# The causal mask of a second attention: on GpSimd after the exponential, or on TensorE before it

### What does this kernel compute?

```python
def _L0_ffn_ref(x, n1_w, n2_w, wq, wk, wv, wo, qn_w, kn_w, gate_w, ...):
    B, T, C = x.shape                     # 4, 256, 128
    h = _rms(x, n1_w)
    q = _rms(heads(wq), qn_w)             # 16 heads of 8
    k = _rms(heads(wk), kn_w)
    v = heads(wv)
    scores = jnp.einsum('bhqd,bhkd->bhqk', q, k) * HD ** (-0.5)
    causal = jnp.tril(jnp.ones((T, T), bool))
    scores = jnp.where(causal[None, None], scores, -jnp.inf)
    attn = jax.nn.softmax(scores, axis=-1)
    ao = jnp.einsum('bhqk,bhkd->bhqd', attn, v).transpose(0, 2, 1, 3).reshape(B, T, C) @ wo.T
    ao = ao.at[:, :, :M].set(0.0)
    x = x + ao
    ...                                   # gate and four experts
```

### What was edited?

For batches 1 to 3, chunks 0 and 1 have no mask products any more; the last score product of the second and the fourth bank signals `qk2_chunk`. In their place POOL passes over the weights that the exponential has written, in place, and writes zero where the key is later than the query: four instructions per batch, two on 128x512 elements (chunk 0) and two on 128x1024 (chunk 1). The first half of `values2` waits for all four. Batch 0 and chunk 2 of every batch are as before.

```diff
+            def causal(b):
+                for n in range(2):
+                    for i in range(2):
+                        pool.wait_ge(s["pair_act"], PAIR["s", b, n, i][2])
+                        exps = pb[2 * (0, 2)[n] + i].rearrange("p (a q) -> p a q", a=(4, 8)[n])[:, :, 0:P]
+                        pool.affine_select(out=exps, in_=exps, compare_op=ALU.is_ge, fill=0.0, base=0,
+                                           pattern=[[0, (4, 8)[n]], [1, P]], channel_multiplier=-1).then_inc(s["masked"], 1)
...
             normalised(3)
+            causal(1)
             rstd_of_y(3)
             rstd_of_x2(3)
+            causal(2)
 
             for h in range(2):
                 rstd(sum_sq[:], rms_eps, ve_rms[:], rs_rms[:], s["f_stat"], s["f_rstd"], s["f_var"], h)
@@
                 pool.tensor_tensor(quarter(x, h), quarter(x, h), quarter(x2, h), ALU.add).then_inc(s["xs_ready"], 1)
 
+                if h == 0:
+                    causal(3)
                 pool.wait_ge(s["gates"], 20 * h + 6)
...
+                on_pool = b > 0 and n < 2
                 for i, j in enumerate(heads):
                     for r in range(4):
                         rows_ = slice(32 * r, 32 * (r + 1))
-                        mm(bank[r][:, wide * i:wide * (i + 1)], k[rows_, j, first:first + P], q[rows_, j, first:S],
-                           start=(i == 0), stop=False, skip_group_check=True)
+                        last = mm(bank[r][:, wide * i:wide * (i + 1)], k[rows_, j, first:first + P], q[rows_, j, first:S],
+                                  start=(i == 0), stop=(on_pool and i == len(heads) - 1), skip_group_check=True)
+                        if on_pool and i == len(heads) - 1 and r % 2:
+                            last.then_inc(s["qk2_chunk"], 1)
+                if on_pool:
+                    return
...
             def values2(b, g):
                 pe.wait_ge(s["pair_act"], PAIR["s", b, 1 + g, 1][2])
+                if b and g == 0:
+                    pe.wait_ge(s["masked"], 4 * b)
```

More of the change, by code:

```diff
@@ L270, in adaln_ffn @@
             v2_zeroed v2_cleared sq_x_ready s64_raw newton
-            operands_zeroed ops_turned pair_act pair_dve qk2_chunk pv2_done o2_evac o2_turned rz2_ready ao_turned
+            operands_zeroed masked ops_turned pair_act pair_dve qk2_chunk pv2_done o2_evac o2_turned rz2_ready ao_turned
             aoT_ready wo_done x3_done
```

### Where does the old version spend its time?

One profiled execution on the slowest core, in us unless ns is written; L12 is line 12 of the kernel. 1 busy time (PEld: TensorE's weight loads), 2 busy tenths in 40 slices (PEclk: granted clock), 3 DMA queues, 4 the chain that ended last, 5 costly groups with the idle time before them and its releaser, 6 DMA issues.

```text
span 245.3 us, 4844 instructions
## 1 busy us (share of the span) xinstructions
PE 214.3 (87%) x1970; PEld 148.1 (60%) x1970; DVE 147.3 (60%) x318; ACT 118.0 (48%) x174; POOL 86.4 (35%) x108
## 2 busy tenths in 40 slices
PE   0288798488999989999998799988988999999995
PEld 0154354442544536634965666766766899898885
DVE  1998778818259099499674393563742556337524
ACT  0307498679275472277116257537648542314140
POOL 3705949991200095294164145110304003012000
PEclk9999999999999999999999999999999999999999
DMA  6910056000000702400800700000000000000000
GB/s 203 420 42 0 0 136 214 4 1 0 3 1 5 171 3 79 98 0 5 170 4 13 164 3 0 3 0 3 3 1 3 0 3 0 21 3 23 21 0 21
DMA packets 5909, 11.31 MB, mean 46 GB/s; under 512 B 800, under 2 KB 4976, under 8 KB 5120
## 3 DMA queue, kind: packets, MB, share of 16 engines
q1 hardware_dynamic: 5888, 11.01, 15.7%
HBM read 10.38 MB, written 0.63 MB: 45 GB/s over the span
## 4 chain that ended last, share of the span: by engine, by line
PE 71%; DVE 12%; ACT 9%; POOL 3%; issue 3%; DMA 2%; DVEq 0%; ACTq 0%
PE banks L1568 14%; PE banks L1313 9%; PE banks L1280 8%; PE banks L1341 6%; PE banks L1333 5%; PE banks L1425 5%; PE banks L1208 3%; ACT probs L587 3%; PE banks L1606 3%; PE banks L1620 3%; ACT probs L628 3%; PE banks L1429 2%; PE banks L1371 2%; PE banks L1449 2%; DMA x<-in_x 2%
## 5 line engine op out<-in xcount | busy, mean ns | idle before, releaser
L930 DVE TENSOR_TENSOR probs<-probs,eb 128x1024 f32<-128x1024 f32 x24 | 31.2, 1344 | 6.5 <-ACT probs L587 6.5
L628 ACT ACTIVATE probs<-banks,shift 128x1024 f32<-128x1024 f32 x24 | 25.7, 1111 | 12.8 <-PE banks L1429 12.8
L1280 PE MATMUL banks<-qt,kT 64*128 64x512 f32 x96 | 25.7, 634 | 3.0 <-ACT probs L587 2.6
L587 ACT ACTIVATE probs<-banks,key_shift 128x1024 f32<-128x1024 f32 x24 | 25.8, 1111 | 5.1 <-PE banks L1333 3.4
L392 POOL TENSOR_TENSOR qin<-qss,minus_half 128x16 f32<-128x16 f32 x8 | 23.1, 2903 | 6.7 <-DVE qss L759 6.6
L1313 PE MATMUL banks<-probs,kvt 128*64 128x512 f32 (+1 forms) x128 | 23.3, 496 | 0.0
L422 POOL TENSOR_TENSOR o_raw<-o_raw,spread 128x256 f32<-128x256 f32 x16 | 15.2, 983 | 23.2 <-DMA spread<-softmax_inverse_sums 23.2
L1208 PE MATMUL banks<-wa,on 128*128 128x512 f32 x32 | 16.4, 638 | 1.2 <-DVE spread L765 1.2
L1568 PE MATMUL banks<-keys_space,wb 128*128 128x256 f32 x72 | 17.3, 382 | 0.0
L1425 PE MATMUL banks<-qt 32*128 32x256 f32 (+1 forms) x256 | 13.9, 341 | 3.3 <-ACT probs L628 1.7
L662 ACT ACTIVATE o_raw<-banks 128x512 f32<-128x512 f32 x12 | 7.2, 598 | 19.8 <-PE banks L1568 19.8
(11 more groups left out here) (212 smaller groups left out, 420.1 us busy)
## 6 DMA issues: line engine op xcount, KB each, us to landing
spread<-softmax_inverse_sums SPq DMA_DIRECT2D x8, 512.0 KB, 5.9
eb<-bias_table SPq DMA_DIRECT2D x4, 512.0 KB, 6.0
wb<-in_wb SPq DMA_DIRECT2D x1, 1842.0 KB, 10.4
wa<-in_wa SPq DMA_DIRECT2D x1, 1160.0 KB, 6.9
x<-in_x SPq DMA_DIRECT2D x1, 512.0 KB, 4.1
out<-x SPq DMA_DIRECT2D x4, 128.0 KB, 1.8
rows<-in_rows SPq DMA_DIRECT2D x1, 456.0 KB, 4.8
softmax_inverse_sums<-zin SPq DMA_DIRECT2D x16, 4.0 KB
```

Source lines behind the costliest of these rows:

```text
L587: nc_.activation(pb[c], sc[:, 1024 * (c % 2):1024 * (c % 2 + 1)], ACT.Exp, bias=key_shift[:, b, k:k + 1]).then_inc(s["exp_done"], 1)
L628: nc_.activation(pb[2 * (0, 2, 1)[n] + i], pair_of(("s", b, n, i)), ACT.Exp, bias=shift2[:, 3:4]).then_inc(s["pair_act"], 1)
L930: v.tensor_tensor(p, p, w, ALU.mult).then_inc(s["mult_done"], 1)
L1280: last = mm(out.rearrange("p (m i) -> p m i", m=rhs.shape[1]), lhs, rhs, start=True, stop=True)
```

### How fast was the old version?

| | before |
|---|---|
| time, median of three | 247.44 us |
| the profiled execution | 247.0 us, span 245.3 us |
| PE busy | 214.3 us (87%) |
| ACT busy | 118.0 us (48%) |
| DVE busy | 147.3 us (60%) |
| POOL busy | 86.4 us (35%), 108 instructions |
| chain that ended last, PE's share | 71% |
| granted TensorE clock | 1.0 in the mean |

### Did it help?

Run time stayed within half a per cent, down by 0.42%.

The kernel became a little faster: 247.03 us against 248.19 us (medians of 14 runs each). The ratio of the two is estimated at 0.9958 with a 95% interval of 0.9940 to 0.9976, which is about 1.0 us.

The account below looks back on a forecast made before the run. TensorE was taken to bound the second attention, with the mask products on the chain that ends last. Gains of 1.5 + 0.1 + 1.0 = 2.6 us, rounded down to 2.4 for signals, gave 245.0 us, range 243.7 to 247.2.

Parts of the forecast that it names:

- the whole 1.5 us is kept: Batch 1: out_product(3) hides the mask and POOL is free again before the statistics of y; 1.5 us gained.
- Batch 2: Values wait for POOL's 1.05 us mask of chunk 1; of some 0.8 us earlier exponential, about 0.1 us is left.
- Batch 3: Second attention, batch 3: 1.4 us gained on TensorE, 0.4 us given back, so 1.0 us.
- The durations of the masks: POOL's masks in batches 1 to 3: estimated 0.6 us for chunk 0 and 1.05 us for chunk 1.
- The way to a slower kernel that was named: Strided masks take 2.1 us for chunk 1; values and inverse roots wait, 3 us or more, near 248.5 us; slower: 0.11.

### Why was the prediction only half right?

**The main cause.** The forecast was a gain of 2.4 us, rounded down from 1.5 + 0.1 + 1.0 for batches 1 to 3. The change gained only about 1.0 us of 247 (ratio 0.9958), because the masks on POOL gave back more than half of what the removed products were worth: 2.01 of 2.96 us by the traces, about 1.3 of 2.35 by the times. In the traces the three stages, from the first scores of batch 1 to the experts, take 45.10 us before, 44.15 us after, and 42.14 us when the twelve masks are shrunk to clearings of 128x4 elements. Of the 2.01 us given back, 0.73 us in batch 1 come from VectorE being blocked while a mask runs, 1.07 us in batch 2 mostly from the values waiting for the last mask, and 0.21 us in batch 3 from that wait too. Against the forecast by stages (2.6 us where the traces show 0.95), 0.73 us are missing by the block in batch 1, 0.40 by a gain of batch 1 that was counted too high, 0.45 in batch 2, and 0.07 in batch 3.

**The step that failed: batch 1's masks are hidden, "the whole 1.5 us is kept".** It kept 0.37 us. The reason given was that out_product(3) lies between the chunk and the values, and that POOL is free again before the statistics of y; both held. What was not asked is what a busy POOL does to VectorE. While a 1.09 us mask ran, VectorE's small scaling instruction took 0.68 us in place of 0.23, and the pair of scalings 1.53 us in place of 0.76; the statistics of y come next in VectorE's order and started 9.61 us after the scores, where 8.87 was possible. With clearings of the same length, which only write, the block was gone and batch 1 took 16.80 us, as with almost no POOL work (16.81); with selects on unused data that nobody waited for it took 17.52 us, as with the change (17.54). So it is the block, not a wait for POOL.

In the kernel before, the statistics waited 0.88 us for TensorE behind that scaling. Taking work off TensorE cut that room to 0.41 us (the idle time in the kernel with clearings of the same length). The block delays the scaling by 0.46 + 0.77 = 1.23 us, so it came onto the path.

The trace of the kernel before could have shown this block. Beside POOL's normalisation product (L422, which reads two tensors in SBUF) two of VectorE's products with two SBUF inputs were stretched: xc (128x256) took 0.94 us, and px (2x32) 0.70 us, where the same shapes took 0.43 and 0.18 us while POOL was idle (161.58 and 85.09). So the select is not the only POOL instruction that does it:

```profile
85.09 0.18 DVE L934 TENSOR_TENSOR px<-px,ebx 2x32 f32<-2x32 f32 x1 [5.42 <-ACT px L594]
...
104.33 8.65 POOL L422 TENSOR_TENSOR on<-on,spread 128x256 f32<-128x256 f32 x8
104.40 0.94 DVE L875 TENSOR_TENSOR xc<-x,rs_rms 128x256 f32<-128x256 f32 x1 [1.08 <-POOL rs_rms L387]
105.27 0.70 DVE L934 TENSOR_TENSOR px<-px,ebx 2x32 f32<-2x32 f32 x1
...
161.58 0.43 DVE L875 TENSOR_TENSOR xc<-x,rs_rms 128x256 f32<-128x256 f32 x1 [1.08 <-POOL rs_rms L387]
```

The Trainium skill, page "SBUF — State Buffer", section "Who interferes with whom", says that VectorE shares one pair of its SBUF ports with GpSimd as an exclusive lock, and that a VectorE instruction with two SBUF inputs contends with a GpSimd instruction that reads SBUF but not with one that only writes. The traces agree: the small scaling took 0.68 us beside a select and 0.22 us beside a clearing.

**Batch 1's gain was also counted too high.** With the masks shrunk to almost nothing it is 1.10 us (17.91 - 16.81), not 1.5. The products that followed the removed ones became dearer. On the chain the two turns behind chunk 0 took 0.37 us in place of 0.22, with 0.05 us of issue behind the next turns, and out_product(3) behind chunk 1 took 3.78 us (read in both kernels with clearings, where it is whole on the chain) in place of 3.58. The removed products stood for 0.54 and 0.97 us. So 0.54 + 0.97 - 0.15 - 0.05 - 0.20 = 1.11 us were to be had. In the timeline before, the first weight load of these groups started 0.11 and 0.22 us ahead of its product, beside the mask products; after, load and product start together (147.09 and 151.02). That the mask products had covered those loads fits this, but no run isolates it.

**Batch 2: mechanism right, size off.** It was said that the values would wait for the last mask and that 0.1 us would be left; 0.35 us were lost. The exponential started 0.64 us earlier relative to the scores (170.60 - 163.56 = 7.04 in place of 172.07 - 164.39 = 7.68), not 0.8: before, ScalarE had waited only 0.28 us for the products of chunk 1 (at 170.36), and then worked without a gap up to this exponential. And the mask took 1.30 us in place of the estimated 1.05, because here VectorE's scaling had started first (171.71 against 171.79) and POOL was the one held up. With the selects that nobody waited for the same happened (a scaling at 173.15, a select at 173.23 that took 1.29 us). Those two terms make 0.16 + 0.25 us of the 0.45 missing.

**Batch 3: the sum right, in part by luck.** A net gain of 1.0 us was forecast and 0.93 us measured. But the forecast was 1.4 us gained and 0.4 given back, and the runs show 1.14 (12.88 - 11.74) and 0.21: both terms were too high, and the errors nearly cancel.

**The durations of the masks were right:** 0.64 and 1.09 us in the undisturbed cases, estimated at 0.6 and 1.05 from POOL's select of 128x128 and its copy of 128x1024. The way to a slower kernel that was named, strided masks at half the speed, did not come about.

### What carries over to other kernels?

Idle room on POOL is not free room: before work that reads SBUF is moved there, list the VectorE instructions with two SBUF inputs that fall into the same time, and what stands behind them in VectorE's order. A busy time that grows on an engine whose instructions are unchanged (147.3 to 151.1 us for 318 of them) is the sign to look for afterwards; beforehand, look for instructions of one shape that take longer beside POOL's work. And when products are taken off the busiest engine, count the gain only up to the next engine in line: each step of the chain has its own slack, here 0.88 us on VectorE ahead of the statistics, and about half a microsecond between the exponential and the values of batch 2.

### What did the runs show of the hardware?

In the rows read here the block lasts to the end of POOL's instruction, also for small VectorE instructions. With the change, VectorE's copy_predicated on 128x16 elements took 0.90 us, from 185.47 to 186.37, beside a select that ended at 186.34; beside a clearing it took 0.18 us. The engine that starts first is not the one held up: a select that started 0.08 us behind a scaling took 1.30 us in place of 1.09.

A clearing is not harmless to everything. In the kernel with clearings as long as the masks, a tensor_scalar on 128x16 elements from SBUF to SBUF still took 0.95 us; it took 0.17 us where the clearings were shrunk to 128x4 elements:

```profile
183.58 1.12 POOL L439 MEMSET eb<- 128x1232 f32 x1 [1.68 <-ACT probs L642]
...
183.78 0.95 DVE L1065 TENSOR_SCALAR ga<-lg 128x16 f32<-128x16 f32 x1
...
185.12 0.18 DVE L1068 COPY_PREDICATED ga<-ga 128x16 f32<-128x16 int32 x1
```

The tensor_scalar began at 183.78 and ended at 184.73, just after the clearing (184.70), while copy_predicated ran undisturbed beside the next one. The same page and section of the Trainium skill lists tensor_scalar among the operations that can enter a mode in which VectorE uses two ports, and says that VectorE in this mode contends with GpSimd, without an exception for instructions that only write. These two rows agree with it, but no run here shows which mode the tensor_scalar was in.
